# Key rows by way of DRAM and a doubled token tile by copies within SBUF, in an attention and expert kernel

## The chip, the cores and the metric

One core of one Trainium2 chip runs the kernel. The metric is device microseconds of one execution; the time before is 957.56 us, the median of three runs (956.12 to 957.58).

## The reference, cut to what matters

32 images of 224 x 224 are cut into 784 patches of 8 x 8, each embedded to 64 numbers, and 32 text tokens are appended: 816 tokens of width 64 an image. Then a single-head attention layer and a layer of 6 experts, each ahead of a layer norm and with a residual:

```python
h = tok(x)                                  # 784 patches -> 64
h = concatenate([h, txt], axis=1)           # 816 tokens
h = h + attn(layernorm(h))                  # softmax(Q K^T / 8) V, biases in Q, K, V
h = h + moe(layernorm(h))                   # top 2 of 6 experts, three 64x64 layers each
```

## The kernel before, in words

Each image's 816 tokens stand as 2 x 408 (HALF) or as 4 x 2 x 102 (ROWS = 102). The work on one image is cut into eight stages, and step s of the program runs each stage on another image, by LAG: X (patches and embedding, lag 0), E (norm 1 and query, lag 1), A (scores by key for the row maxima, lag 2), B (scores transposed, exp and the first half of the blend, lag 3), P (rest of the blend, values, residual, norm 2, lag 4), T (router, logits, expert weights, lag 5), F (experts, lag 6), R (result, lag 7). There are 39 steps: 0 to 6 fill (`fill_0` to `fill_6`), 7 to 31 are `steady`, 32 to 38 drain. In each step every engine's order is written out by hand, as a list of calls in the queue's own function; banks of PSUM are given out by the tables STEADY_USES, FILLING_USES and DRAINING_USES at the head of the program, one line for each use in the order in which TensorE fills them. Semaphores `filled` and `drained` count the uses of the eight banks.

What touches the change:
- GpSimd's `norm` and `norm_end` (L925 to L950) form the normed tokens xn. `norm` waits for the row sums of `total1` (VectorE, L2337), makes mean (L932), centred tokens xc (L934) and their squares (L937); VectorE's `variance1` (L2344) sums the squares; `norm_end` has rstd (L944) and xn (L950). For stage E xn is 102 x 1024: every token twice, the second time by ScalarE's `double1` (L1883).
- TensorE's `norm1_turned(S, h)` (L1307) transposes the doubled tokens, h = 0 and 1, four transposes each, into one bank each; so x1 (hi and lo parts, ScalarE's `high1`, L1875, and VectorE's `low1`, L2320) has all 816 tokens on rows 0 to 63 and again on rows 64 to 127. `scores` (L1161) and `query` (L1137) read each token half on its own row half; `scores_t` (L1150) reads any tile of 128 tokens on both row halves.
- TensorE's `keys_turned` (L1267) turns x1 back, in tiles of 128 tokens: 14 products with eye_pair (7 tiles, hi and lo) into two banks; ScalarE's `copy_keys` (L1897) takes them to `keys`, which `attend` (L1176) uses as weights with the exp tiles `probs`.
- SyncE's queue: `body` (L850) issues in each step the next image's 28 pixel loads (L813), the text (L820), the result's two stores (L861, L863) after a wait for `add_moe`, and, after a wait for the weights' copy, the store of the expert weights share_rows (L871), a wait for its landing, and four broadcast loads `spread` (L879), which `scale_chunk` (VectorE, L2472) reads in the next step. The image's ring has four places.

## Time and profile before

| what | us |
|---|---|
| median of three runs | 957.56 |
| the profiled execution's own time | 955.17 |
| its span | 953.4 |
| TensorE busy | 904.9 (95%) |
| VectorE busy | 741.8 (78%) |
| ScalarE busy | 506.9 (53%) |
| GpSimd busy | 414.9 (44%) |

Busy is the time in which an engine has some instruction under way; matmuls overlap one another, so the times of single groups sum to more. Mean granted TensorE clock 0.992. 56.08 MB moved by DMA in the span.

### The profile page before, as it was taken

To read this page: it belongs to the slowest core of one execution; us is meant where nothing else is said; L and a number is where in the kernel's file an instruction comes from. 1 tells how busy PE (TensorE), PEld (TensorE's weight loads), DVE (VectorE), ACT (ScalarE), POOL (GpSimd) and SP (SyncE) were. 2 spreads that over 40 slices of the span, in tenths; PEclk is the share of its full clock that TensorE was granted. 3 is DMA by queue.
4 is the path that set the end of the run, shared out by engine and by line. 5 is a ranking of instruction groups with operands and counts; after the bars stand their busy time and mean duration, and the time that the engine had idled before them with its cause. 6 is when DMAs were issued, how large, how long until landed. Compare 5 with 4: busy or idle time off the path is not lost.

```text
span 953.4 us, 22406 instructions
## 1 busy us (share of the span) xinstructions
PE 904.9 (95%) x7066; PEld 586.3 (61%) x7066; DVE 741.8 (78%) x2085; ACT 506.9 (53%) x1217; POOL 414.9 (44%) x482
## 2 busy tenths in 40 slices
PE   1389999999999999999999999999999999999997
PEld 1266656666666666666666666666766666656543
DVE  0368778888888888888888888888988888888573
ACT  0046656565555655555566555555665555555432
POOL 2246644455444544554445435544454445443220
PEclk9979999999999999999999999999999999999999
DMA  2111033333223333332233333322333332102243
GB/s 29 17 17 16 7 64 62 72 71 71 46 44 72 72 64 70 72 70 50 41 71 72 64 71 71 71 56 44 63 72 67 69 71 67 53 23 63 65 111 85
DMA packets 159886, 56.08 MB, mean 59 GB/s; under 512 B 121627, under 2 KB 159772, under 8 KB 159772
## 3 DMA queue, kind: packets, MB, share of 16 engines
q1 hardware_dynamic: 157064, 54.37, 28.6%
q8 instruction: 60, 0.98, 0.5%
q10 hardware_dynamic: 2708, 0.28, 0.2%
q14 instruction: 54, 0.44, 0.2%
HBM read 47.27 MB, written 7.31 MB: 57 GB/s over the span
## 4 chain that ended last, share of the span: by engine, by line
PE 86%; DVE 2%; DMA 1%; issue 0%; POOL 0%; ACT 0%; SPq 0%; DVEq 0%; ACTq 0%
PE work L1176 15%; PE work L1150 14%; PE work L1192 14%; PE work L1210 7%; PE work L1137 7%; PE work L1161 6%; PE work L1246 3%; PE work L1289 2%; PE work L1307 2%; PE work L1202 2%; PE work L1267 2%; PE work L1219 2%; PE work L1331 2%; PE work L1228 1%; PE work L1255 1%; PE work L1296 1%
## 5 line engine op out<-in xcount | busy, mean ns | idle before, releaser
L1814 ACT ACTIVATE probs<-work 128x408 f32<-128x408 f32 (+1 forms) x448 | 208.0, 511 | 128.8 <-PE work L1150 127.2
L2449 DVE TENSOR_REDUCE row_max<-work 128x1 f32<-128x408 f32 (+1 forms) x448 | 241.2, 574 | 13.5 <-PE work L1161 12.6
L1176 PE MATMUL work<-probs,keys 128*64 128x408 f32 x896 | 177.3, 509 | 0.0
L1192 PE MATMUL work<-act,w 128*64 128x408 f32 x768 | 158.8, 515 | 0.8 <-DVE scaled L2472 0.7
L932 POOL TENSOR_TENSOR mean<-total,one_of_d 102x8 f32<-102x8 f32 x64 | 13.2, 206 | 291.4 <-DVE total L2337 291.3
L944 POOL TENSOR_TENSOR rstd<-var,minus_half 102x8 f32<-102x8 f32 x64 | 104.8, 1638 | 50.5 <-DVE var L2346 50.4
L2472 DVE SCALAR_TENSOR_TENSOR scaled<-work,minus_b,spread 128x408 f32<-128x408 f32 x192 | 119.4, 638 | 7.0 <-PE work L1192 3.7
L1176 PEld LDWEIGHTS work<-probs,keys 128*64 128x64 f32 x896 | 62.6, 137 | 84.2 <-issue 77.7
L1827 ACT ACTIVATE act<-work 128x408 f32<-128x408 f32 x192 | 95.1, 519 | 28.0 <-PE work L1192 13.5
L2344 DVE TENSOR_REDUCE squares<-sq 102x8 f32<-102x512 f32 x64 | 43.5, 680 | 72.0 <-POOL sq L937 71.9
L1161 PE MATMUL work<-x_hi,query_hi 64*128 64x408 f32 x448 | 95.9, 398 | 3.0 <-ACT query_exact L1915 2.2
L1150 PE MATMUL work<-shifted_hi,x_hi 64*128 64x408 f32 x448 | 92.3, 404 | 1.2 <-DVE scaled L2472 0.8
L1192 PEld LDWEIGHTS work<-act,w 128*64 128x64 f32 x768 | 49.5, 136 | 66.3 <-issue 57.5
L1210 PE MATMUL work<-scaled,w 128*64 128x408 f32 x384 | 88.1, 516 | 0.2 <-DVE scaled L2472 0.2
L984 POOL TENSOR_TENSOR shifted_lo<-shifted_exact,shifted_hi 128x408 fp32r<-128x408 f32 x32 | 33.7, 1054 | 119.0 <-ACT shifted_hi L1921 119.0
L1150 PE MATMUL work<-shifted_lo,x_hi 64*128 64x408 f32 x448 | 79.9, 346 | 0.0
L1150 PE MATMUL work<-shifted_hi,x_lo 64*128 64x408 f32 x448 | 79.6, 345 | 0.0
L1161 PEld LDWEIGHTS work<-x_hi,query_hi 64*128 64x128 f32 x448 | 48.4, 188 | 44.6 <-issue 39.0
L974 POOL TENSOR_TENSOR max_diag<-ident,minus_max 128x512 fp32r<-128x512 f32 (+2 forms) x96 | 60.2, 639 | 28.3 <-DVE minus_max L2460 28.0
L950 POOL TENSOR_TENSOR xn<-xc,rstd 102x512 f32<-102x512 f32 x64 | 66.9, 1045 | 5.0
L934 POOL TENSOR_TENSOR xc<-h,mean 102x512 f32<-102x512 f32 x64 | 66.8, 1044 | 5.0
L937 POOL TENSOR_TENSOR sq<-xc 102x512 f32<-102x512 f32 x64 | 66.7, 1043 | 5.0
(154 smaller groups left out, 1653.6 us busy)
## 6 DMA issues: line engine op xcount, KB each, us to landing
spread<-share_rows SPq DMA_DIRECT2D x128, 306.0 KB, 5.4
pixels<-in_x SPq DMA_DIRECT2D x882, 7.0 KB
out<-result SPq DMA_DIRECT2D x32, 196.0 KB
share_rows<-exact_t SPq DMA_DIRECT2D x32, 19.1 KB, 1.4
h<-in_txt SPq DMA_DIRECT2D x32, 8.0 KB
out<-result SPq DMA_DIRECT2D x32, 8.0 KB
pixels<-in_x ACTq DMA_DIRECT2D x14, 7.0 KB
w<-in_L_ffn_expert_w SPq DMA_DIRECT2D x4, 48.0 KB
```

What stands on the lines that cost most here:

```text
L934: pool.tensor_tensor(groups(xc[k][:, :]), groups(x_ap), wide(mean[:, :]), ALU.subtract).then_inc(step, 1)
L944: pool.tensor_tensor(rstd[:, :], var[:, :], minus_half[0:ROWS, :], ALU.pow).then_inc(step, 1)
L950: pool.tensor_tensor(normed, groups(xc[k][:, :]), wide(rstd[:, :]), ALU.mult).then_inc(step, 1)
L1150: mm = pe.matmul(banks[h][:, 0:HALF], x1[a][rows, S.ring1("B"), tile], shifted[b][rows, S.side("B"), :], start=(i == 0), stop=(i == len(PA ...
L1161: mm = pe.matmul(banks[h][:, 0:HALF], query_hi[rows, S.side("A"), t * P:(t + 1) * P], x1[0][rows, S.ring1("A"), h * HALF:(h + 1) * HALF], ...
L1176: mm = pe.matmul(bank[h * D:(h + 1) * D, 0:HALF], keys[:, S.ring1(stage), t, :], probs[:, S.prob(stage, t), h * HALF:(h + 1) * HALF], star ...
L1192: mm = pe.matmul(bank[rows, 0:HALF], w2[:, chunk(c)[1], rows], act1[:, c % 4, :], start=True, stop=True)
L1210: pe.matmul(work[when(S, "moe").bank][h * D:(h + 1) * D, 0:HALF], w3[:, q, :], scaled[:, c, :], start=False, stop=(c >= CHUNKS - 2)).then_ ...
L1814: act.activation(probs[0:n, S.prob("B", t), h * HALF:(h + 1) * HALF], take_from(u)[0:n, 0:HALF], ACT.Exp, scale=SCALE).then_inc(drained[u. ...
L1827: act.activation(act1[:, c % 4, :], take_from(u)[:, 0:HALF], ACT.Relu).then_inc(drained[u.bank], 1)
L2449: dve.tensor_reduce(row_max[0:n, t, h:h + 1], work[u.bank][0:n, 0:HALF], AX.X, ALU.max).then_inc(drained[u.bank], 1)
L2472: dve.scalar_tensor_tensor(out=scaled[:, c, :], in0=work[u.bank][:, 0:HALF], scalar=minus_b2[:, q:q + 1], in1=spread[:, S.side("F"), c, :] ...
```

## The change

The doubled norm goes: xn1 is 102 x 512, double1, the second half of norm1_turned, keys_turned, copy_keys and eye_pair are removed (two operations fewer in `prepare`). SyncE writes the normed rows to a DRAM tensor key_rows and reads them back in tiles of 128 tokens as raw_keys; ScalarE adds 1/64 in `add_keys` and writes `keys`. `high1` and `low1` write each half of the tokens to its own row half alone; SyncE then copies the two halves of both parts to the other row half. The order of calls in each queue and the bank tables are written anew.

```diff
+        raw_keys = sb("raw_keys", [P, 2, NT, D])
+        key_rows = nc.dram_tensor("key_rows", (2, TOK, D), F32, kind="Internal").ap()
...
 def body(S):      # SyncE, after load_text(S) and ahead of the R and T parts
+                if S.runs("E"):
+                    k = S.side("E")
+                    sp.wait_ge(norm_step[1], S.count("E", 5))
+                    if S.has("E", 2):
+                        sp.wait_ge(key_rows_loaded[k], 32 * (S.image("E") // 2))
+                    for h in range(2):
+                        sp.dma_start(key_rows[k, h * HALF:(h + 1) * HALF].rearrange("(t r) d -> r t d", t=TT),
+                                     xn[1][:, :].rearrange("r (t h d) -> r t h d", t=TT, h=2)[:, :, h]
+                                     ).then_inc(key_rows_stored, 16)
+                    sp.wait_ge(key_rows_stored, 32 * S.count("E", 1))
+                    if S.has("E", 2):
+                        sp.wait_ge(keys_ready, S.count("E", 1, back=2))
+                    n = P * (NT - 1)
+                    sp.dma_start(raw_keys[:, k, 0:NT - 1, :], key_rows[k, 0:n].rearrange("(t p) d -> p t d", p=P)
+                                 ).then_inc(key_rows_loaded[k], 16)
+                    sp.dma_start(raw_keys[0:TOK - n, k, NT - 1, :], key_rows[k, n:TOK]
+                                 ).then_inc(key_rows_loaded[k], 16)
+                    j = S.ring1("E")
+                    wait_read(sp, use(S, "norm1"))
+                    if S.has("E", RING1):
+                        for h in range(2):
+                            wait_read(sp, last_use(S, "scores_t", NT - 1, h))
+                    for part in range(2):
+                        for h in range(2):
+                            cols = slice(h * HALF, (h + 1) * HALF)
+                            sp.dma_start(x1[part][(1 - h) * D:(2 - h) * D, j, cols].bitcast(F32),
+                                         x1[part][h * D:(h + 1) * D, j, cols].bitcast(F32)).then_inc(tokens_doubled[j], 16)
...
 def norm_end      # GpSimd
-                normed = xn[k][:, :].rearrange("p (g k d) -> p g k d", g=G, d=D)[:, :, 0, :]
-                pool.tensor_tensor(normed, groups(xc[k][:, :]), wide(rstd[:, :]), ALU.mult).then_inc(step, 1)
+                    if k == 1:
+                        pool.wait_ge(key_rows_stored, 32 * S.count(stage, 1, back=1))
+                pool.tensor_tensor(groups(xn[k][:, :]), groups(xc[k][:, :]), wide(rstd[:, :]), ALU.mult).then_inc(step, 1)
...
 def scores_t      # TensorE
+                        pe.wait_ge(tokens_doubled[S.ring1("B")], 64 * (S.image("B") // RING1 + 1))
 def attend
-                        for i in range(2):
-                            wait_read(pe, last_use(S, "keys", i))
+                        pe.wait_ge(keys_ready, S.count(stage, 1))
-            def keys_turned(S):
...
+            def norm1_turned(S):
                 if S.runs("E"):
-                    pe.wait_ge(norm1_doubled, S.count("E", 1))
...
+                    pe.wait_ge(norm_step[1], S.count("E", 5))
+                    turn_tokens(S, "norm1", xn[1])
...
+            def high1(S):      # ScalarE; double1 and copy_keys are gone
+                    if S.has("E", RING1):
+                        act.wait_ge(tokens_doubled[k], 64 * (S.image("E") // RING1))
+                    for h in range(2):
+                        rows = slice(h * D, (h + 1) * D)
+                        done = act.activation(x1[0][rows, k, h * HALF:(h + 1) * HALF],
+                                              take_from(u)[rows, 0:HALF], ACT.Copy, bias=1.0 / D)
+            def add_keys(S):
+                    act.wait_ge(key_rows_loaded[k], 32 * (S.image("A") // 2 + 1))
...
+                    act.activation(keys[:, S.ring1("A"), 0:NT - 1, :], raw_keys[:, k, 0:NT - 1, :], ACT.Copy,
+                                   bias=1.0 / D)
+                    act.activation(keys[0:last, S.ring1("A"), NT - 1, :], raw_keys[0:last, k, NT - 1, :], ACT.Copy,
+                                   bias=1.0 / D).then_inc(keys_ready, 1)
...
+            def low1(S):      # VectorE
+                    for h in range(2):
+                        rows = slice(h * D, (h + 1) * D)
+                        cols = slice(h * HALF, (h + 1) * HALF)
+                        done = dve.scalar_tensor_tensor(
+                            out=x1[1][rows, k, cols], in0=work[u.bank][rows, 0:HALF], scalar=1.0 / D,
+                            in1=x1[0][rows, k, cols].bitcast(F32), op0=ALU.add, op1=ALU.subtract)
```

The new order of one steady step, S left out. TensorE: attend P 3, 4, 5, expert_out R 4, 5, attend P 6, scores 0, 1, 2, scores_t 0, attn 0, 1, router, patches_turned, scores_t 1, hidden1 F 1, scores_t 2, scores 3, logits, scores 4, hidden2 0, 1, 2, scores_t 3, scores 5, scores_t 4, hidden1 F 2, scores_t 5, scores 6, norm1_turned, back, embed, hidden2 3, 4, scores_t 6, hidden1 T 0, query, expert_bias, hidden2 5, attend B 0, 1, max_over_features, norm2_turned, expert_out F 0, 1, 2, 3, attend B 2, weights_turned. (Before, weights_turned stood right after norm2_turned, with expert_out F 2, 3 and attend B 2 behind it, and expert_out F 0, 1 ahead of hidden2 5.)

VectorE: total1, variance1, row_maximum 0.0 to 2.0, attn_rows, row_maximum 2.1, routed_low, residual, row_maximum 3.0, read_logits, row_maximum 3.1, 4.0, scale_chunk 0, route 1, scale_chunk 1, row_maximum 4.1, scale_chunk 2, row_maximum 5.0, route 2, negate_max 0, row_maximum 5.1, total2, route 3, negate_max 1, row_maximum 6.0, 6.1, add_moe, low1, route 4, 5, scale_chunk 3, negate_max 2, route 6, variance2, route 7 to 13, add_bias, route 14 to 16, scale_chunk 4, route 17, 18, scale_chunk 5, route 19, shifted_sum, route 20, 21, low2.

VectorE's fill_6 now begins: total1, routed_low, variance1, row_maximum 0.0, 0.1, read_logits, route 1, attn_rows, scale_chunk 0; before it began total1, routed_low, variance1, read_logits, route 1, scale_chunk 0, attn_rows.

## Rows read from the trace of the kernel before

**Rows 1.** Windows view, one steady step: length, busy us (instructions) of each engine, clock, DMA.

```profile
core 0: us, PE busy (x) PEld busy (x) DVE busy (x) ACT busy (x) POOL busy (x), PEclk, DMA share, GB/s
473.70:500.86 27.16, 27.16 (x222) 18.07 (x220) 22.76 (x65) 15.66 (x40) 12.75 (x14) 1.00 0.31 64
```

**Rows 2.** Waits view, VectorE, the same step: us in total, times, longest.

```profile
DVE squares L2344 <- POOL sq L937: 2.8, 1, 2.8
DVE expo_sum L2397 <- ACT expo L1856: 0.6, 1, 0.6
DVE shifted_exact L2539 <- PE work L1331: 0.2, 1, 0.2
```

**Rows 3.** Timeline, VectorE, a steady step: start us, length us, instruction, idle before it.

```profile
501.45 0.68 DVE L2337 TENSOR_REDUCE total<-h 102x8 f32<-102x512 f32 x1
504.92 0.69 DVE L2344 TENSOR_REDUCE squares<-sq 102x8 f32<-102x512 f32 x1 [2.79 <-POOL sq L937]
...
513.23 0.64 DVE L2472 SCALAR_TENSOR_TENSOR scaled<-work,minus_b,spread 128x408 f32<-128x408 f32 x1
```

**Rows 4.** Timeline, GpSimd, the same stretch.

```profile
501.42 1.06 POOL L984 TENSOR_TENSOR shifted_lo<-shifted_exact,shifted_hi 128x408 fp32r<-128x408 f32 x1 [4.08 <-ACT shifted_hi L1921]
502.43 0.21 POOL L932 TENSOR_TENSOR mean<-total,one_of_d 102x8 f32<-102x8 f32 x1
502.72 1.04 POOL L934 TENSOR_TENSOR xc<-h,mean 102x512 f32<-102x512 f32 x1
503.84 1.04 POOL L937 TENSOR_TENSOR sq<-xc 102x512 f32<-102x512 f32 x1
```

**Rows 5.** Timeline, SyncE's queue, a steady step.

```profile
477.86 13.69 SPq L813 DMA_DIRECT2D pixels<-in_x  x28
491.59 0.30 SPq L820 DMA_DIRECT2D h<-in_txt  x1
493.40 0.33 SPq L861 DMA_DIRECT2D out<-result  x1
493.78 0.37 SPq L863 DMA_DIRECT2D out<-result  x1
500.93 0.33 SPq L871 DMA_DIRECT2D share_rows<-exact_t  x1
502.38 2.57 SPq L879 DMA_DIRECT2D spread<-share_rows  x4
```

**Rows 6.** Chain of waits in order of time, a steady step: start us, us on the chain.

```profile
482.13 0.59 PE work L1267 x12
...
482.83 0.11 PE work L1267
...
490.31 0.50 PE work L1307 x4
...
491.25 0.35 PE work L1307 x4
```

**Rows 7.** Groups by line, ScalarE: busy us, mean ns | idle us before.

```profile
L1883 ACT ACTIVATE xn<-xn 102x512 f32<-102x512 f32 x32 | 20.2, 632 | 11.4 <-POOL xn L950 11.4
L1897 ACT ACTIVATE keys<-work 128x256 f32<-128x256 f32 x64 | 20.1, 370 | 3.4 <-PE work L1267 3.4
```

**Rows 8.** DMA issues and the landing of spread (last line, from the tile's view).

```profile
spread<-share_rows SPq DMA_DIRECT2D x128, 306.0 KB, 5.4
share_rows<-exact_t SPq DMA_DIRECT2D x32, 19.1 KB, 1.4
...
DMA to landing us min/median/max: 3.7/5.4/6.9
```

**Rows 9.** Timeline of SyncE's queue at the end, and its last wait.

```profile
950.59 0.32 SPq L861 DMA_DIRECT2D out<-result  x1
950.96 0.37 SPq L863 DMA_DIRECT2D out<-result  x1
...
SPq L885 <- DMA out<-result: 1.6, 1, 1.6
```

**Rows 10.** Timeline, SyncE's queue, filling steps; first and last of five loads.

```profile
34.92 12.51 SPq L813 DMA_DIRECT2D pixels<-in_x  x28
...
88.59 13.27 SPq L813 DMA_DIRECT2D pixels<-in_x  x28
...
119.71 0.33 SPq L871 DMA_DIRECT2D share_rows<-exact_t  x1
```

**Rows 11.** Timeline, VectorE, step 6.

```profile
126.93 0.63 DVE L2472 SCALAR_TENSOR_TENSOR scaled<-work,minus_b,spread 128x408 f32<-128x408 f32 x1
```

More of the change, by code:

```diff
@@ L105 @@
-    ("T", ("hidden1", 0), 0),
-    ("T", ("hidden1", 1), 7),
-    ("E", ("query", 0), 2),
-    ("E", ("query", 1), 5),
-    ("F", ("hidden2", 3), 1),
-    ("B", ("blend",), 4),
-    ("F", ("hidden2", 4), 3),
-    ("F", ("moe",), 2),
-    ("F", ("hidden2", 5), 5),
-    ("A", ("shift",), 1),
-    ("P", ("norm2",), 0),
-    ("T", ("weights",), 6),
+    ("A", ("scores", 6, 1), 1),
+    ("E", ("norm1",), 7),
+    ("R", ("back",), 5),
+    ("X", ("embed",), 3),
+    ("F", ("hidden2", 3), 4),
+    ("F", ("hidden2", 4), 0),
@@ L117 @@
+    ("B", ("scores_t", 6, 0), 1),
+    ("B", ("scores_t", 6, 1), 6),
+    ("T", ("hidden1", 0), 2),
+    ("T", ("hidden1", 1), 5),
+    ("E", ("query", 0), 4),
+    ("E", ("query", 1), 7),
+    ("F", ("moe",), 1),
+    ("F", ("hidden2", 5), 6),
+    ("B", ("blend",), 4),
+    ("A", ("shift",), 2),
+    ("P", ("norm2",), 3),
+    ("T", ("weights",), 2),
 )
@@ new lines @@
+        ("B", ("scores_t", 5, 1), 0),
+        ("B", ("blend",), 4),
+        ("B", ("scores_t", 6, 0), 7),
+        ("B", ("scores_t", 6, 1), 5),
+        ("A", ("scores", 6, 0), 3),
+        ("A", ("scores", 6, 1), 0),
+        ("X", ("embed",), 2),
+        ("F", ("hidden1", 4), 1),
+        ("F", ("hidden1", 5), 7),
+        ("F", ("hidden2", 3), 3),
+        ("F", ("hidden2", 4), 1),
+        ("E", ("norm1",), 5),
+        ("A", ("shift",), 2),
+        ("T", ("hidden1", 0), 7),
+        ("T", ("hidden1", 1), 0),
@@ new lines @@
+        ("F", ("hidden2", 3), 7),
+        ("F", ("moe",), 1),
+        ("B", ("blend",), 2),
+        ("A", ("scores", 6, 0), 4),
+        ("A", ("scores", 6, 1), 5),
+        ("E", ("query", 0), 6),
+        ("E", ("query", 1), 0),
+        ("F", ("hidden2", 4), 7),
+        ("F", ("hidden2", 5), 5),
+        ("B", ("scores_t", 5, 0), 3),
+        ("B", ("scores_t", 5, 1), 6),
+        ("A", ("shift",), 4),
+        ("R", ("back",), 0),
+        ("T", ("hidden1", 0), 7),
+        ("T", ("hidden1", 1), 3),
@@ new lines @@
+    (
+        ("T", ("router",), 3),
+        ("T", ("logits",), 3),
+        ("P", ("attn", 0), 1),
+        ("P", ("attn", 1), 2),
+        ("F", ("hidden2", 0), 7),
+        ("F", ("hidden1", 2), 6),
+        ("F", ("hidden1", 3), 0),
+        ("F", ("hidden1", 4), 3),
+        ("F", ("hidden1", 5), 7),
+        ("F", ("hidden2", 1), 5),
+        ("T", ("hidden1", 0), 0),
+        ("T", ("hidden1", 1), 4),
+        ("F", ("hidden2", 2), 6),
+        ("F", ("hidden2", 3), 7),
+        ("R", ("back",), 1),
+        ("F", ("moe",), 3),
+        ("F", ("hidden2", 4), 2),
+        ("F", ("hidden2", 5), 5),
+        ("T", ("weights",), 7),
+        ("P", ("norm2",), 6),
+    ),
@@ new lines @@
+    (
+        ("T", ("router",), 4),
+        ("F", ("hidden1", 2), 0),
+        ("F", ("hidden1", 3), 2),
+        ("R", ("back",), 6),
+        ("T", ("logits",), 7),
+        ("F", ("hidden2", 0), 0),
+        ("F", ("hidden1", 4), 1),
+        ("F", ("hidden1", 5), 7),
+        ("T", ("hidden1", 0), 3),
+        ("T", ("hidden1", 1), 2),
+        ("F", ("hidden2", 1), 6),
+        ("F", ("moe",), 5),
+        ("F", ("hidden2", 2), 0),
+        ("F", ("hidden2", 3), 1),
+        ("F", ("hidden2", 4), 0),
+        ("T", ("weights",), 7),
+        ("F", ("hidden2", 5), 6),
+    ),
@@ L1319, in query @@
                         pe.wait_ge(prep_copied, 5)
-                    banks = [take(S, "query", h, after=[use(S, "norm1", 0), use(S, "norm1", 1)]) for h in range(2)]
+                    banks = [take(S, "query", h, after=[use(S, "norm1")]) for h in range(2)]
                     on_row_tiles(banks, score_w, 0,
@@ L1556, in steady @@
                 norm2_turned(S)
-                weights_turned(S)
+                expert_out(S, "F", 0)
+                expert_out(S, "F", 1)
                 expert_out(S, "F", 2)
@@ L1615, in drain_1 @@
                 attend(S, "P", 4)
-                expert_out(S, "R", 4)
+                attend(S, "P", 5)
                 scores(S, 0)
```

1621 lines of the change are left out of this document (720 added, 901 removed).

## The prediction

> **What bounds the kernel now.** First the busy time of each engine over one steady step: the step lasts 27.16 us, TensorE is busy for all of it, VectorE for 22.76, ScalarE for 15.66, GpSimd for 12.75, at the full granted clock [rows 1]. One step works on parts of eight images, and 25 of the 39 steps (7 to 31) are steady, so a microsecond in the steady step is 25 in the result. Second, what VectorE waits for in that step: three waits, 2.8 + 0.6 + 0.2 us [rows 2]. Of its 4.4 idle us the other 0.8 is the short gaps between dependent route operations. So VectorE needs 22.76 + 0.8, some 23.55 us without waits, and the 2.8 is no slack: `steady` calls total1 and variance1 with nothing between them, and GpSimd's mean, centring and square lie between the two [rows 3, 4]. The change keeps that pair together. Third, SyncE's queue: it issues 28 pixel loads (13.69 us), text, two stores of the result, one store of weights, four spreads, and stands idle from 491.9 to 493.4 and from 494.15 to 500.93 [rows 5]; 1.5 + 6.75 leaves 18.9 us of a step in use. Three queues are therefore full or near full: TensorE 27.16, VectorE 26.3 with its forced wait, SyncE 18.9.
>
> **Removed from TensorE.** (a) keys_turned, 14 products. The chain of the step shows 12 of them in 0.59 us and one more in 0.11, mixed with the two products of scores 3 [rows 6]; with the last one 0.8 us. (b) norm1_turned's second half: the two halves cost 0.50 and 0.35 us [rows 6]; 0.4. Together 1.2 us of each step. The new order also puts weights_turned, a full-width product, between the column-tiled products attend B 2 and attend P 3, and norm2_turned next to expert_out; the same kind of first product after another kind costs 0.50 against 0.35 in those rows, so I add back 0.15 at one such place and stay at 26.1 us as TensorE's floor (26.0 to 26.3).
>
> **Removed and added on ScalarE, VectorE, GpSimd.** ScalarE loses double1 (632 ns) and two key copies (370 ns each) and gains add_keys, two copies of 128x384 and 48x64, at most the 740 ns removed [rows 7]; it has 11.5 us free, so this is nothing, and would show only as a late exp. High1 and low1 stay two operations each, on half the rows and the same 408 columns: no gain and no loss in VectorE's 23.55. GpSimd's new wait for the previous image's key store is met a step earlier.
>
> **VectorE in the new step.** Its forced wait can shrink a little: GpSimd's mean began at 502.43, just after shifted_lo, though total1 was done at 502.13 [rows 3, 4]; after the change scale_chunk 5 no longer stands between shifted_sum and total1, so GpSimd is not freed earlier against it. 0.21 + 1.04 + 1.04 and the hops are 2.5. So 23.55 + 2.5 = 26.05, and some of the waits for expo and shift (0.8 now) will remain. Both engines thus have a floor of about 26.1 where before TensorE alone had one 0.8 to 1.1 above the other, and each makes the other wait: I take 26.5 us a step, ends 26.1 and 27.0. Gain 0.66 x 25 = 16.5 us.
>
> **Added on SyncE: part E.** Behind load_text and ahead of the result's stores the queue issues two key stores, WAITS until both have landed, issues two loads, waits for low1, and issues four copies within SBUF. Behind that wait stand the four copies, the result's stores, the weights' store, the spreads and the next 28 pixel loads. Issue of two loads: 0.33 to 0.37 each, 0.75; four copies at the 0.33 of share_rows, which also has one run per row, 1.5 [rows 5]. The store's landing is in no row of before. The nearest: share_rows (19 KB) lands in 1.4 us, spreads (306 KB) in 3.7 to 6.9 [rows 8]; the last result store, 196 KB in pieces of 512 B, was issued at 950.59, the next at 950.96, and SyncE waited 1.6 us after it, so 2.3 from issue to landing [rows 9]. The two key stores are 104 KB each with as many pieces (408, of 256 B). Low end, both side by side: 0.4 + 2.3 = 2.7. High end, as the slowest spread: 6.9. I take two result stores one behind the other, 2.3 + 1.9 = 4.2, as it is the nearest in kind. Part E: 4.2 + 0.75 + 1.5 + 0.05 = 6.5 us (5.0 to 9.2).
>
> The Trainium skill (DMA: Bandwidth & Descriptors, "Why a DMA increments its semaphore by 16 and not by 1") lets a transfer run on the largest number of engines up to 16 that divides its slowest dimension, so 102 rows would go on 6 engines and 98 on 14; no row here counts engines. By that rule the packets of a key store take 14/6 of a result store's, and as an estimate by this page the landing would be nearer 5 than 4.2.
>
> In steady state this is covered: 18.9 + 6.5 = 25.4 us of 26.5. It costs nothing there, and the cover is 1.1 us. The weights' product moves to the step's end, so the spreads come about 1.4 us later in it; before, they were issued from 502.38 to 504.95 and landed within 5.4 us in the median [rows 5, 8], near 510, and scale_chunk 0 came at 513.23 [rows 3]: the 3 us of cover become 1.5.
>
> **In the filling steps it is not covered.** There SyncE runs without a pause: loads of images 2 to 6 from 34.92 to 101.86, five of 12.4 to 13.3 us, 64.2 together [rows 10], and it could run ahead because nothing in its queue waited for the norm. Then the first weights' store went at 119.71 [rows 10] and the first scale_chunk at 126.93, with every spread only just landed [rows 11]. Now bodies 1 to 5 each hold one part E: 34.9 + 64.2 + 5 x 0.35 of text = 100.9, plus 5 x 6.5 = 133.4. The first spread is 13.7 us late; VectorE stops in fill_6 at scale_chunk 0 with the row maxima behind it, and TensorE then has no banks. About 2 us are regained as two row maxima and attn_rows now stand before that chunk. Loss 11.7 us.
>
> **Draining steps.** No loads and no part E after step 32; two steps lose keys_turned, one the second norm1 half: 2 us gained.
>
> **Sum.** -16.5 + 11.7 - 2 = -6.8 us. The profiled execution took 955.17 us (span 953.4), 2.4 below the median of 957.56; so 948.4 for a like execution and 950.8 against the median. Forecast 950.
>
> **Rivals.**
> (A) Forecast, 0.45: step 26.5, filling late by 9 to 13 us, and 0.2 either way in the step: 942 to 957, 950.
> (B) Store side by side, and TensorE alone sets the step, 0.16: 26.1 x 25 gives -26.5; part E of 5.0 makes the filling 5 x 5.0 - 20.8 = +4.2; less 2: -24, 933.5. For it: TensorE never idles in the step before and the order was written out anew. Against: VectorE's floor of 26.05 leaves nothing for waits.
> (C) SyncE becomes the bound, 0.24, slower. The step is then 18.9 + E, and the whole is 25 x (18.9 + E - 27.16) + 5E - 22.8. It is above 26.5 from E = 7.6, and the sum passes zero at 7.6 to 7.7. The place is the wait for key_rows_stored; the signs are idle SyncE there and VectorE waiting for spreads in each step. At E = 8.5: +6 + 19.7, 983. For it: 256 B pieces, and 102 rows divide badly. Against: the result store's 2.3. By the same page of the Trainium skill (Specifications) transfers below 512 B are read, modified and written; no row tells 256 B from 512 B pieces, and by that rule E would be nearer 8 than 6.5.
> (D) The coupling eats the step's gain, 0.15: step 27.0, -4 + 11.7 - 2 = +5.7, 963. For it: a new order of three queues with floors so near each other; against: VectorE had 0.8 of waits to give.
> That the change does not do what it says is not in question: products and copies are gone from the program, and no other work replaces them on TensorE.
>
> **How the numbers follow.** A measurement of this kernel can tell about 0.2% (1.9 us) from no change. A gives faster 0.39 of its 0.45, the rest same; B is faster; C slower but for 0.02; D same 0.04, slower 0.09, faster 0.02. Faster 0.57, same 0.12, slower 0.31. The range leaves out the upper part of C (E above 8.2) and the lower part of B: 933 to 976; the forecast's own is 942 to 957.
>
> **What the changed profile would show.** TensorE records down by 18 per step; a steady step of 26.5 (26.1 to 27.0) with TensorE idle now and then for row_max or scaled; VectorE's wait for the square still 2.5 to 2.8; SyncE's wait for key_rows at 3 to 4 us; part E 6.5 between text and the result's stores; the first share_rows store near 133 and the first scaled near 140 instead of 119.7 and 126.9. I am wrong if the first share_rows store stays below 124, if the step is 27 or more, or if SyncE no longer waits for weights in a step.

## The result and the profile after

The changed kernel takes 973.89 us (median of four runs, 966.86 to 975.1) against 957.57 for the kernel before on the same chip: a ratio of 1.016, 95% interval 1.0134 to 1.0186. It is 16.3 us slower. The profiled execution took 973.15 us, span 971.1. The forecast was 950 us, a gain.

The stores of the shares (share_rows) are a good clock for this kernel, as SyncE issues one for each image: store 0 ends the filling, stores 6 to 26 lie in steady steps. Their issue times, from the timeline of SyncE's queue in each profile, show where the time went:

| us | before | after | forecast |
|---|---|---|---|
| store 0 | 119.7 | 138.2 | 133.4 |
| store 6 | 283.4 | 302.2 | |
| mean step, store 6 to 26 | 27.17 | 27.14 | 26.5 |
| store 26 to the end of the span | 126.6 | 126.2 | 124.6 |

So the whole loss is made before store 6 (18.8 us), and the steady step, which was to pay for it, is as long as it was. (Landing, below, is the time from a transfer's issue until its data are there.) One steady step of after, windows view (as [rows 1]; it begins at weights_turned's product):

```profile
core 0: us, PE busy (x) PEld busy (x) DVE busy (x) ACT busy (x) POOL busy (x), PEclk, DMA share, GB/s
491.67:518.46 26.79, 26.74 (x204) 16.45 (x203) 22.79 (x64) 15.48 (x37) 12.79 (x15) 1.00 0.46 92
```

TensorE has 18 products fewer, as forecast, and is full. An undisturbed step is 26.8, not 27.14, and this one is. From store to store the distances range from 25.9 to 28.3 us; before, nearly all were within 0.1 of 27.17. What disturbs them is in SyncE's waits over the whole execution (engine, line, releaser: us in total, times, longest):

```profile
SPq L848 <- DMA key_rows<-xn: 82.3, 32, 3.2
...
SPq L886 <- DMA share_rows<-exact_t: 39.5, 32, 2.6
SPq L878 <- ACT exact_t L1842: 27.5, 9, 10.7
```

The last line is the wait for the weights, in which SyncE is ahead of the work. In the same view of before it was 204.1 us in 31 waits, the idle time of [rows 5]. Now the view has it 9 times in 32 images: in the other 23 the weights were ready and the queue was not. The timeline of SyncE's queue for one cycle shows how it is filled:

```profile
492.70 0.32 SPq L878 DMA_DIRECT2D share_rows<-exact_t  x1
494.39 2.63 SPq L886 DMA_DIRECT2D spread<-share_rows  x4
497.07 13.85 SPq L793 DMA_DIRECT2D pixels<-in_x  x28
...
511.37 0.79 SPq L841 DMA_DIRECT2D key_rows<-xn  x2
514.81 0.38 SPq L848 DMA_DIRECT2D raw_keys<-key_rows  x1
515.23 1.10 SPq L850 DMA_DIRECT2D raw_keys<-key_rows  x1
516.44 1.14 SPq L860 DMA_DIRECT2D x_hi<-x_hi  x2
517.62 1.25 SPq L860 DMA_DIRECT2D x_lo<-x_lo  x2
518.91 0.58 SPq L868 DMA_DIRECT2D out<-result  x1
519.53 0.41 SPq L870 DMA_DIRECT2D out<-result  x1
520.38 0.32 SPq L878 DMA_DIRECT2D share_rows<-exact_t  x1
```

From one share_rows to the next are 27.68 us. The only gaps are two waits for a landing (1.4 behind share_rows, 2.6 behind the key stores) and 0.4 ahead of the last line, where the weights had been ready since 519.0. Part E takes 518.91 - 511.37 = 7.54. Here L850 took 1.10, in other steps 0.54; 7.0 without that. Over the 19 cycles with pixel loads from store 6 on, and without its waits for the weights, SyncE needs 27.0 us in the mean, in single cycles 25.2 to 28.3; TensorE needs 26.8. The step is now one of them, now the other, and a short cycle does not make good for a long one. How the lateness reaches TensorE shows in 6 of these steps; of one of them, first VectorE's timeline, then TensorE's:

```profile
613.08 0.64 DVE L2423 SCALAR_TENSOR_TENSOR scaled<-work,minus_b,spread 128x408 f32<-128x408 f32 x1 [1.73 <-PE work L1170]
614.27 0.45 PE L1159 MATMUL work<-shifted_hi,x_hi 64*128 64x408 f32 x2 [1.69 <-DVE row_max L2400]
```

Behind the late scaled stands a row maximum, and TensorE waits for that one: 6.3 us in the six steps, near the 20 x 0.35 by which the mean lies above 26.79. The view names a product of TensorE as what ended the wait of scaled, but scaled does not read it (L1170 belongs to scores); the four spreads were issued from 603.66 to 605.7 and the slowest landed after 7.3 us, so the last one near 613.0. That it was the spread is inferred from these times.

In the filling the same queue, its first and its last part E ahead of store 0, and the first scale_chunk on VectorE, which [rows 11] had at 126.93:

```profile
34.94 12.57 SPq L793 DMA_DIRECT2D pixels<-in_x  x28
...
47.90 0.82 SPq L841 DMA_DIRECT2D key_rows<-xn  x2
51.36 0.39 SPq L848 DMA_DIRECT2D raw_keys<-key_rows  x1
...
54.88 7.13 SPq L793 DMA_DIRECT2D pixels<-in_x  x16
...
131.26 0.79 SPq L841 DMA_DIRECT2D key_rows<-xn  x2
...
138.22 0.58 SPq L878 DMA_DIRECT2D share_rows<-exact_t  x1
```

```profile
145.67 0.64 DVE L2423 SCALAR_TENSOR_TENSOR scaled<-work,minus_b,spread 128x408 f32<-128x408 f32 x1 [4.16 <-DMA spread<-share_rows]
```

47.90 to 54.88 and 131.26 to 138.22: part E is 7.0 us in both, 3.4 of it from the first key store's issue to the landing of the second. VectorE waits 4.16 for the spreads.

### The profile page after: what moved, and what is told of

Its sections match the earlier page's. It is cut to its first block, busy times and chain, and to the rows that moved or that the text cites. A ratio compares the mean times of both kernels' runs of the same rounds, so it can differ in the third digit from the quotient of the medians.

```text
span 971.1 us, 21521 instructions
## 1 busy us (share of the span) xinstructions
PE 897.8 (92%) x6490; PEld 543.0 (56%) x6490; DVE 745.4 (77%) x2083; ACT 499.9 (51%) x1185; POOL 416.3 (43%) x482
## 4 chain that ended last, share of the span: by engine, by line
PE 78%; SPq 12%; DMA 4%; issue 2%; DVE 2%; ACT 0%; DVEq 0%; ACTq 0%
PE work L1184 14%; PE work L1159 14%; PE work L1200 14%; SPq L793 8%; PE work L1218 7%; PE work L1145 7%; PE work L1170 5%; PE work L1254 3%; PE work L1291 2%; PE work L1210 2%; PE work L1284 2%; DMA spread<-share_rows 2%; PE work L1227 2%; PE work L1320 2%; DMA key_rows<-xn 2%
## 5 line engine op out<-in xcount | busy, mean ns | idle before, releaser
L2423 DVE SCALAR_TENSOR_TENSOR scaled<-work,minus_b,spread 128x408 f32<-128x408 f32 x192 | 121.6, 636 | 24.5 <-DMA spread<-share_rows 10.2
L1159 PE MATMUL work<-shifted_hi,x_hi 64*128 64x408 f32 x448 | 96.1, 422 | 9.7 <-DVE row_max L2400 7.9
L1170 PE MATMUL work<-x_hi,query_hi 64*128 64x408 f32 x448 | 81.3, 400 | 9.0 <-ACT query_exact L1890 4.5
L1218 PE MATMUL work<-scaled,w 128*64 128x408 f32 x384 | 82.6, 515 | 1.3 <-DVE scaled L2423 1.3
L1159 PEld LDWEIGHTS work<-shifted_hi,x_hi 64*128 64x128 f32 x448 | 44.9, 189 | 67.4 <-issue 44.6
L1200 PEld LDWEIGHTS work<-act,w 128*64 128x64 f32 x768 | 45.0, 136 | 60.0 <-issue 24.9
L1170 PEld LDWEIGHTS work<-x_hi,query_hi 64*128 64x128 f32 x448 | 42.4, 194 | 37.9 <-issue 28.2
```

The lines of the kernel that those rows point to most:

```text
L1159: mm = pe.matmul(banks[h][:, 0:HALF], x1[a][rows, S.ring1("B"), tile], shifted[b][rows, S.side("B"), :], start=(i == 0), stop=(i == len(PA ...
L1170: mm = pe.matmul(banks[h][:, 0:HALF], query_hi[rows, S.side("A"), t * P:(t + 1) * P], x1[0][rows, S.ring1("A"), h * HALF:(h + 1) * HALF], ...
L1200: mm = pe.matmul(bank[rows, 0:HALF], w2[:, chunk(c)[1], rows], act1[:, c % 4, :], start=True, stop=True)
L1218: pe.matmul(work[when(S, "moe").bank][h * D:(h + 1) * D, 0:HALF], w3[:, q, :], scaled[:, c, :], start=False, stop=(c >= CHUNKS - 2)).then_ ...
L2423: dve.scalar_tensor_tensor(out=scaled[:, c, :], in0=work[u.bank][:, 0:HALF], scalar=minus_b2[:, q:q + 1], in1=spread[:, S.side("F"), c, :] ...
```

## Experiments

The theories, as the expectations name them. **Q**: SyncE's queue is the cause, in the filling by its length and in the steady steps by the wait for the key stores' landing, behind which everything else stands. **V**: in the old order of calls VectorE's own cycle is as long as TensorE's, so that products taken from TensorE alone bring nothing. **O**, formed after the first eight runs: the new order of the filling steps costs by itself. Where the expectations speak of step 6, store 6 is meant. Ratios are to runs of the kernel before on the same chip; the 17 kernels stand in one table, with the stores' times of issue in us and the mean step from store 6 to 26:

| kernel | median us | ratio, interval | store 0 | store 6 | mean step |
|---|---|---|---|---|---|
| b_plus_e | 979.6 | 1.0255, 1.0226 to 1.0284 | 138.4 | 307.0 | 27.13 |
| b_no_keys | 954.38 | 0.9975, 0.9966 to 0.9985 | 120.1 | 283.4 | 27.14 |
| a_no_wait | 985.61 | 1.0317, 1.0291 to 1.0343 | 129.4 | 297.6 | 26.79 |
| a_on_act | 1011.93 | 1.0585, 1.056 to 1.061 | 134.5 | 304.5 | 28.28 |
| a_copies_first | 958.81 | 1.0021, 1.0012 to 1.0031 | 131.8 | 294.8 | 26.79 |
| a_pool | 988.97 | 1.0342, 1.0322 to 1.0361 | 139.5 | 308.1 | 26.99 |
| b_no_keys_v | 1029.68 | 1.0762, 1.0746 to 1.0778 | 119.3 | 297.7 | 30.18 |
| b_v | 1031.49 | 1.0781, 1.0765 to 1.0796 | 120.0 | 298.5 | 30.19 |
| a_old_fill | 956.23 | 1.0005, 0.9992 to 1.0018 | 125.6 | 291.9 | 26.79 |
| a_old_fill_e | 974.7 | 1.0185, 1.0168 to 1.0203 | 136.8 | 303.6 | 27.12 |
| b_plus_e_cf | 965.92 | 1.0101, 1.0088 to 1.0114 | 127.9 | 293.3 | 27.20 |
| a_old_order | 975.6 | 1.0199, 1.0186 to 1.0213 | 126.0 | 292.8 | 27.48 |
| a_old_fill_px7 | 962.02 | 1.0045, 1.0029 to 1.0061 | 132.9 | 299.3 | 26.79 |
| a_old_fill_px14 | 976.42 | 1.0218, 1.0193 to 1.0243 | 150.6 | 318.2 | 26.79 |
| a_copies_first_px7 | 963.43 | 1.0073, 1.0056 to 1.0091 | 136.8 | 298.2 | 26.81 |
| a_late_loads | 956.99 | 1.0004, 0.9991 to 1.0018 | 125.0 | 290.6 | 26.88 |
| a_fill_no_keys | 950.49 | 0.9937, 0.9924 to 0.995 | 121.7 | 286.1 | 26.81 |

**One half of the change at a time.** b_plus_e is the kernel before with part E added on SyncE, into memory that nobody reads (stores, wait and loads as in the change):

```diff
 def body(S):
...
+                if S.runs("E"):
...
+                            sp.dma_start(copied[(1 - h) * D:(2 - h) * D, to],
+                                         x1[part][h * D:(h + 1) * D, j, cols].bitcast(F32)).then_inc(tokens_doubled, 16)
```

> The kernel before, unchanged in its products, with a part E like the change's added to SyncE's queue at the same place (key stores, the wait for their landing, two loads, the wait for low1, four copies within SBUF into a tile that nobody reads). Theory Q (SyncE's queue costs the time, in the filling steps): the first share_rows store goes from 119.7 to about 138, the steady step stays 27.16 as 18.9 + 7.0 still fits in it, so 957.6 + 18 = 975 us. Rival P (the new order on TensorE and VectorE costs the time): nothing of that is in here, so 958 to 961.

Store 0 came at 138.4 and the time at 979.6: part E alone, with all the old work and all the old order, makes the change's whole delay and more (store 6 at 307.0, 23.6 us late, the time 4.6 above the theory's). TensorE doesn't read the copies here, so the delay needs no wait of TensorE for them. The steady mean stayed at 27.13 with steps from 25.6 to 28.5, the jitter of after.

b_no_keys removes instead of adding:

```diff
-                keys_turned(S)
-                copy_keys(S, 0)
-                copy_keys(S, 1)
```

> The kernel before without keys_turned and copy_keys; attend's keys are a constant, so the key rows are left out of the computation. It prices the 14 products in the old order. If they are worth what the chain showed (0.8 us of each of about 32 steps), 957.6 - 25 = 932 us, or 937 where VectorE's floor of 26.3 takes over. If products in a full TensorE step are worth only what the whole change gave in an undisturbed steady step (27.16 to 26.8), 946 us.

Missed: 14 products less a step and the step is 27.14. TensorE was busy for 26.68 of it. TensorE's timeline, at the place where keys_turned stood (compare [rows 6], 482.13 to 482.94), has the whole of the missing 0.46 us, in brackets with what ended it:

```profile
481.53 0.35 PE L1145 MATMUL work<-x_hi,query_hi 64*128 64x408 f32 x2
482.17 0.46 PE L1145 MATMUL work<-x_hi,query_hi 64*128 64x408 f32 x2 [0.29 <-DVE routed L2439]
482.57 0.53 PE L1210 MATMUL work<-router,routed 128*102 128x24 f32 x4
483.27 0.45 PE L1134 MATMUL work<-shifted_hi,x_hi 64*128 64x408 f32 x2 [0.17 <-DVE row_max L2407]
```

and the chain of waits passes there through VectorE:

```profile
480.18 0.74 DVE attn L2456 x2
...
481.44 0.58 DVE routed L2439
482.02 0.03 issue
482.05 1.08 DVE row_max L2407 x2
```

In the kernel before, the fourteen products filled the time in which TensorE would have waited for VectorE. The chain of [rows 6] gave their length, and not what their absence would bring. That is V at one place.

b_v and b_no_keys_v were to prove V by filling VectorE's wait of 2.8 us [rows 2] with three row maxima:

```diff
                 total1(S)
-                variance1(S)
                 row_maximum(S, 0, 0)
                 row_maximum(S, 0, 1)
                 row_maximum(S, 1, 0)
+                variance1(S)
```

> The kernel before with only that move on VectorE, all products in place. Theory V: TensorE's own work is 27.16, so nothing is gained: 955 to 958. If VectorE alone had set the step: 940.

> The kernel before without keys_turned and copy_keys (as in b_no_keys: the key rows are a constant and left out), and in steady VectorE takes row_maximum 0.0, 0.1 and 1.0 between total1 and variance1. Theory V (b_no_keys kept its step of 27.1 because VectorE's program, 23.5 of work and 3.6 of waits, is itself 27.1 long, so TensorE's missing 0.8 us bring nothing): with the 2.8 us wait filled the step falls to TensorE's own 26.35 and the time to 954 - 25 x 0.75 = 935 us. Rival (something else holds 27.1, the products are hidden or the step is held by ScalarE): 950 to 956.

Both missed: 30.2 us a step. The waits view of b_v for one step:

```profile
DVE row_max L2449 <- PE work L1161: 3.6, 1, 3.6
```

The row maxima now stand ahead of variance1 and wait 3.6 us for scores that TensorE writes later, and GpSimd's next work waits for the variance. The move didn't fill the wait, it replaced it by a longer one. It says nothing for or against V. TensorE's granted clock was 0.95 from 298 to 902 us of b_v, against 1.00 in the steady steps of before, so a part of the 3 us goes with the lower clock.

**The wait taken away.** a_no_wait has the key loads of the previous image at the head of SyncE's next body, so that nobody stands behind the landing:

```diff
 def body(S):
+                if S.runs("A"):
+                    k = S.side("A")
+                    sp.wait_ge(key_rows_stored, 32 * S.count("A", 1))
...
+                    sp.dma_start(raw_keys[:, k, 0:NT - 1, :], key_rows[k, 0:n].rearrange("(t p) d -> p t d", p=P)
+                                 ).then_inc(key_rows_loaded[k], 16)
...
                 if Step(S.at + 1).runs("X"):
                     load_image(Step(S.at + 1))
```

> The changed kernel with the two key loads moved to the head of the next body on SyncE, so that SyncE no longer waits for the landing of the key stores (2.7 us a step). Theory Q: the first share_rows store comes 5 x 2.7 = 13.5 us earlier, SyncE's cycle falls from about 27 to 24.3 us and all steady steps become 26.8, together -13.5 - 9 = 951 us. Rival P: 972 to 974.

The steady part held: all steps are 26.8 but for one of 26.96. Store 0 came 8.8 us sooner and not 13.5. The time is 985.6 all the same, since a late key load hits ScalarE where add_keys stands early in its list (waits view, ScalarE):

```profile
ACT keys L1873 <- DMA raw_keys<-key_rows: 62.8, 28, 11.5
```

Two of these waits, 7.7 and 11.5 us, lie in the first draining steps (844 and 882 us), and store 26 to the end of the span took 146.9 us instead of 126.2. a_on_act issues the whole of part E from ScalarE's queue (the loads at the head of a step, the stores ahead of high1, the copies at the end), a_pool the key stores and loads from GpSimd's (the loads ahead of norm1_end, the stores behind it). The store in a_on_act, and in a_pool with pool for act:

```diff
-                        sp.dma_start(key_rows[k, h * HALF:(h + 1) * HALF].rearrange("(t r) d -> r t d", t=TT),
...
+                        act.dma_start(key_rows[k, h * HALF:(h + 1) * HALF].rearrange("(t r) d -> r t d", t=TT),
+                                      xn[1][:, :].rearrange("r (t h d) -> r t h d", t=TT, h=2)[:, :, h]
+                                      ).then_inc(key_rows_stored, 16)
```

> The changed kernel with all of part E issued from ScalarE's queue: key stores ahead of high1, key loads at the head of the next step, the four copies at the step's end. Theory Q: the first share_rows store is back near 120 and SyncE's cycle is 19 us; steady steps 26.8: 974 - 18 - 9 = 947 us, a few more if ScalarE's 4.5 us of issuing hold up exps. Rival P: 970 or more.

> The changed kernel with key stores and key loads issued from GpSimd's queue, the stores right behind xn and the loads of the image before behind the squares; the four copies stay on SyncE (2.4 us). Theory Q: SyncE's cycle is 21.4, the first share_rows store comes 5 x 4.6 = 23 us earlier, so it is held by the route again: 974 - 18 - 9 = 947 us if GpSimd issues four transfers in its 14 idle us without delaying mean or rstd; where it delays rstd, VectorE's cycle grows and steady steps pass 27: 965.

Both missed. On ScalarE a DMA takes the queue about as long as on SyncE; timeline of a_on_act:

```profile
503.64 1.15 ACTq L1851 DMA_DIRECT2D x_hi<-x_hi  x2
504.82 1.26 ACTq L1851 DMA_DIRECT2D x_lo<-x_lo  x2
506.18 0.55 ACTq L1836 DMA_DIRECT2D raw_keys<-key_rows  x1
506.77 0.76 ACTq L1838 DMA_DIRECT2D raw_keys<-key_rows  x1
507.63 0.51 ACT L1790 ACTIVATE moe_t<-work 128x408 f32<-128x408 f32 x1 [3.54 <-PE work L1143]
```

For 3.9 us ScalarE, busy for half of a step only, issues DMAs and can't copy moe_t, and TensorE waits 0.7 for that; the step is 28.3. In a_pool the filling was no shorter (139.5) and the tail longer (138.2 us from store 26 to the end). In the filling SyncE's queue was no longer full in these two: ahead of store 0 it waits 22.0 us for low1 in a_pool, and 13.8 for the weights in a_on_act. So store 0 can come that late without it; how much of this is the moved issues and how much the new order, no run separates. An engine with idle time is not a free queue: what counts is what stands behind the issue in its list.

**The wait moved behind the copies.** a_copies_first changes the order inside part E and nothing else; the two key loads move with their wait:

```diff
                                      ).then_inc(key_rows_stored, 16)
-                    sp.wait_ge(key_rows_stored, 32 * S.count("E", 1))
...
                     j = S.ring1("E")
                     wait_read(sp, use(S, "norm1"))
...
+                    sp.wait_ge(key_rows_stored, 32 * S.count("E", 1))
...
```

> The changed kernel with part E in another order on SyncE: key stores, wait for low1, the four copies, and only then the wait for the stores' landing and the two key loads, so that the copies' 2.4 us of issuing cover the landing. SyncE has all of part E, about 4.4 us instead of 7.0. Theory Q (SyncE's queue holds the filling steps and, at 27, the steady ones): first share_rows store near 125, steady steps all 26.8, and no stall in the draining steps: 974 - 13 - 9 = 952 us. Rival (what was gained in a_no_wait's steady steps came from the loads being late, not from the wait): 968 or more.

The steps became 26.8, all of them, and the kernel 15 us faster than the change. The filling gained less than the theory said: store 0 at 131.8 and not near 125, the time 958.8 and not 952. Its SyncE waits again for the weights, as in before:

```profile
SPq L878 <- ACT exact_t L1842: 88.3, 30, 10.7
```

It is still 0.2% slower than before; the filling (store 6 at 294.8 against 283.4) eats the steady gain of 0.38 x 25 = 9.5 us.

**Order of the lists.** In a_old_fill the filling steps have before's lists and banks again, in a_old_fill_e too but with the change's own order in part E; b_plus_e_cf is b_plus_e with the copies first; a_old_order has before's lists everywhere. One place of many in a_old_fill, TensorE's list of a filling step:

```diff
-                patches_turned(S)
-                scores(S, 1)
-                scores_t(S, 1)
...
+                scores(S, 1)
+                patches_turned(S)
+                scores_t(S, 1)
```

> The changed kernel with the copies ahead of the key loads' wait, and in the filling steps the orders of the kernel before (its lists of all engines and its banks, without the products and copies that the change removes; the addition to the key rows stands at the end of ScalarE's list in each filling step). Theory O (the new filling order costs by itself: the shift's products of step 3 came at 106.9 with the copies first and at 97.0 in the kernel before, and patches of step 3 at 76.4 against 66.7): they come by 98 to 101 here, the first store of the shares at 122 to 126 (131.8 with the copies first), steady steps stay 26.8, the time is 949 to 954. Rival Q (only SyncE's queue delays the filling): first store at 131, about 958.

> As a_old_fill, but with the key rows' and copies' block on SyncE in the change's own order (stores, wait, loads, copies). Theory that two causes stand side by side, SyncE's queue and the filling order, each nearly enough alone: first store of the shares at 136 to 139, since the kernel before with the same block had 138.4, steady mean 27.1, 971 to 976, no better than the change. Rival (the order alone is the change's delay): first store at 125 to 130, 960 to 966.

> The kernel before with the block of key stores, loads and copies added into memory that nobody reads, as b_plus_e (979.6 us, first store 138.4), but with the copies ahead of the wait for the stores' landing. Theory Q: SyncE stands some 2.4 + 3 us less in each filling step: first store at 125 to 130, steady steps 27.1 to 27.2, 961 to 969. Rival: the two waits' sum is what counts wherever it stands: first store 136 or later, over 975.

> The changed kernel with the copies ahead of the wait, and all lists and banks of the kernel before (filling, steady and draining), without the products and copies that the change removes. It tells what the new steady order is worth, apart from the products that are gone. Theory V (in the old order VectorE's cycle of 27.1 holds the step, as in b_no_keys, where the products of the keys were gone and the step stayed 27.14): steady steps 27.0 to 27.2, the time some 7 to 9 us over a_old_fill. Rival P (the products that are gone, those of the norm's second half too, are the gain of 0.36 a step): steady steps 26.7 to 26.8 or less, the time that of a_old_fill within 2 us.

O was right for store 0 (125.6) and wrong for the time: at store 6 the old order is only 2.9 us ahead of the new one (291.9 against 294.8), and the median gained 2.6, not 5 or more. With the change's own part E the old filling order gains nothing (303.6 against 302.2). The profiled execution of a_old_fill took 960.17, 4 over its median, so its tail of 130.0 us is not to be read. Q was right both times: 11.7 us at store 6 between a_old_fill_e and a_old_fill, 13.7 between b_plus_e and b_plus_e_cf, by the place of one wait and the two loads behind it.

a_old_order is the one that tells about the steady step, and both of its theories missed low. The same products are gone as in a_old_fill, whose steady lists are new, and its step is 27.48, not 26.79 and not 27.1. The windows view gives 26.74 us of busy TensorE in its 27.50, and 26.79 in 26.79 for a_old_fill. In the chain of waits of a_old_order the step passes through VectorE as in b_no_keys, and a second time through ScalarE and VectorE:

```profile
491.59 0.74 DVE attn L2449 x2
492.33 0.49 DVE row_max L2400
...
501.21 0.77 ACT act L1800 x2
...
503.67 0.60 DVE x_lo L2271
504.27 0.14 issue
504.40 1.39 PE work L1145 x12
```

So in the old order fewer products leave TensorE idle. The new order is worth 0.69 us a step, and only with it do the missing products count.

**What is left of the filling.** With both mends store 6 is 8.5 us late. The three px kernels issue 7 or 14 of the 28 pixel loads of images 2 to 6 from ScalarE's queue; in its lists fill_1 to fill_5:

```diff
                 patches_copy(S)
+                last_pixels(Step(S.at + 1), range(BAND // 2))
...
+                last_pixels(Step(S.at + 1), range(BAND // 2, BAND))
                 query_copy(S, 1)
```

> As a_old_fill (956.2 us, first store of the shares 125.6, step 6 at 291.9), but 7 of the 28 pixel loads of images 2 to 6 are issued from ScalarE's queue. Theory (SyncE's issue time is the rest: 4.9 us in each filling step, of which 7 loads at 0.44 give back 3.1): first store at 121 to 123, step 6 at 287 to 289, 951 to 954 us. Rival (the copies' way to the scores, or ScalarE's own added 3 us of issue, is what counts): step 6 stays at 291 or comes later, 956 or over.

> As a_old_fill_px7 with 14 of the 28 pixel loads on ScalarE's queue. Theory: SyncE's block of 4.9 us is more than made up by 6.2, first store at 119 to 122, step 6 at 284 to 287, 948 to 952 us, if ScalarE has room for 6 us more in steps that it is 60% busy. Rival: ScalarE's issues stand ahead of the exponentials, so TensorE's attend waits: step 6 at 290 or later, 955 or over.

> The change with the copies ahead of the wait (958.8 us, first store 131.8, step 6 at 294.8) and 7 of the 28 pixel loads of images 2 to 6 on ScalarE's queue, in the change's own filling order. Theory (the new order has TensorE wait for pixels that come by SyncE's queue, so both mend each other): first store at 127 to 129, step 6 at 290 to 292, 954 to 956. Rival (the new order's loss lies in its own waits and not in SyncE's queue): first store stays at 131 or over, 958 to 960.

All three theories missed; the bounds of the first two rivals held (step 6 later, over 956 and 955). The loads come late from a ScalarE that waits for other things first. TensorE, timeline of a_old_fill_px7:

```profile
71.78 0.92 PE L1273 MATMUL work<-ident,pixels 98*128 98x98 f32 x4 [5.37 <-DMA pixels<-in_x]
```

They don't tell what SyncE's issue time costs, as the delay only moved to another queue. a_fill_no_keys does it by removal, and a_late_loads moves the key loads into SyncE's wait for the shares' landing. First a_fill_no_keys, then a_late_loads:

```diff
+                    real = S.image("E") >= 5
...
-                    for h in range(2):
+                    for h in range(2 if real else 0):
```

```diff
                                  ).then_inc(exact_stored, 16)
+                    if S.runs("E"):
+                        load_keys(S)
                     sp.wait_ge(exact_stored, 16 * S.count("T", 1))
```

> As a_old_fill, but images 0 to 4 have no key stores and no key loads (their key rows are a constant); everything else is as it was, the four copies too. SyncE issues 2.0 us less in each of the filling steps up to the first store. Theory (SyncE's issue time is the rest): the first store at 118 to 121, step 6 at 285 to 288, 949 to 953 us. Rival (what holds the filling now is the wait of the second half's scores for the copies): the first store at 124 to 126, 955 or over.

> As a_old_fill (956.2 us, first store of the shares 125.6, its spreads from 128.2, step 6 at 291.9), but the two key loads stand behind the shares' store and ahead of the wait for its landing, where SyncE stood 1.4 to 2.6 us with nothing to do. Theory (SyncE's issue time of the block is on the way): the first store comes 1.3 us sooner (124 to 124.5), the spreads some 1 us sooner, step 6 at 290.5 to 291, steady steps 26.8, 954.5 to 955.5 us. Rival (no part of the rest): unchanged within 0.5 us.

Without the key stores and loads of five images, store 6 stands at 286.1 and the time at 950.49: 5.8 of the 8.5 us go with two stores and two loads a step, in a queue that has no gap in these steps. The timeline of a_old_fill's SyncE in such a step:

```profile
83.69 0.79 SPq L841 DMA_DIRECT2D key_rows<-xn  x2
84.52 1.27 SPq L852 DMA_DIRECT2D x_hi<-x_hi  x2
85.83 1.24 SPq L852 DMA_DIRECT2D x_lo<-x_lo  x2
87.17 0.54 SPq L858 DMA_DIRECT2D raw_keys<-key_rows  x1
87.75 0.62 SPq L860 DMA_DIRECT2D raw_keys<-key_rows  x1
88.42 12.49 SPq L793 DMA_DIRECT2D pixels<-in_x  x28
```

These are 2.0 us of issue in each of five steps, and yet store 0 came only 3.9 us sooner: in a_fill_no_keys SyncE has gaps again, three waits for low1 ahead of the copies, 7.5 us in all, and its queue is no longer what holds store 0. The other 2.7 us are left, by subtraction, to the copies and to that wait ahead of them; no run took the copies away. a_late_loads had store 0 earlier by 0.6 and store 6 by 1.3 us (the latter as its theory said), and the same time as a_old_fill within the intervals; a few of its steady steps were 27.1 to 27.5. For the time it is inconclusive. No version that computes the whole result beats the kernel before; the two best are equal to it. A kernel that fills by before's products and goes over to the DRAM round trip in the steady steps wasn't tried.

## Why the prediction was wrong

The sum was -16.5 (steady) + 11.7 (filling) - 2 (draining). Measured, by the first table: +18.8 up to store 6 (the first steady steps lie in it), 20 x (27.14 - 27.17) = -0.6 up to store 26, and -0.4 behind it. Their sum, 17.8, is the 17.7 us between the two spans.

**The step that failed** is "In steady state this is covered: 18.9 + 6.5 = 25.4 us of 26.5". Both terms were small. Everything on SyncE outside part E is 19.7 us in the mean of the 19 cycles, not 18.9, and 27.68 - 7.54 = 20.1 in the cycle shown: the result's stores 1.5 with their gaps for 0.75, the shares' landing 1.7 for 1.45, and more such pieces. The 18.9 was no slip of reading. The cycles of before have 18.9 in the mean too (17.8 to 19.9), and those of a_copies_first, whose queue has idle time again, 19.0. In the queue without idle time the same work took 0.8 longer; why, no run shows. Part E is 7.0 undisturbed and 7.3 in the mean, up to 8.4, not 6.5. Of the cover of 1.1 us in a step of 26.5 nothing was left, and single cycles scatter by more than that. The total of 27.0, in single cycles up to 28.3, lies above TensorE's 26.8. That is rival C, with its place (the wait for key_rows_stored) and its sign (idle SyncE there) as told. Only VectorE's share of the sign was smaller: it waits for late spreads in 6 of the 19 steps (0.3 to 1.7 us, with the reservation made above), not in each. C's own sum had the base of 18.9 too; with 19.7 its threshold for E would have been 6.8 and not 7.6, below the 7.3 measured.

**The step of 26.5** was also wrong, by 0.3: an undisturbed step is 26.79. TensorE's floor is not 26.1. Of the 1.2 us of removed products 1.1 are gone (0.81 of keys_turned, 0.26 of norm1_turned), but about 0.7 comes back. In the timelines, from one start to the next, attend takes 5.15 where it took 4.99, hidden2 4.59 for 4.31, scores 2.01 for 1.90, scores_t 4.49 for 4.38, each summed over a step. For attend and hidden2 it is the order: in a_old_order they take 4.98 and 4.33. I had added back 0.15 at one place. VectorE's floor of 26.05 did not bind in the new order. So even with SyncE mended the gain was 0.38 a step and not 0.66: 9.5 us for 16.5.

**The filling**: store 0 was forecast at 133.4 and came at 138.2. Five blocks of part E, four of 6.9 to 7.0 and one of 8.1, give 3.3 of these 4.8 us, the loads between them 1.5. The mechanism was right: from 35 to 139 us SyncE waits for nothing but the landing of the key stores, 12.9 us in five waits. TensorE's granted clock fell as well, to 0.83 from 80 to 120 us and 0.91 from 120 to 160, where before had 1.00 (and 0.83 from 40 to 80), with TensorE idle for longer (busy for 32.3 of the 40 us from 80 on, 39.0 in before). That can't have moved store 0, as SyncE waited for no engine ahead of it. The loss did not shrink afterwards: 18.5 us late at store 0, 18.8 at store 6, where I had taken 13.7 and given 2 back. It is made up thus, in us at store 6, each from a pair of runs: 11.7 the key stores' landing waited for ahead of the copies (a_old_fill_e less a_old_fill), 5.8 the issue of key stores and loads (a_old_fill less a_fill_no_keys), 2.7 the rest (the copies and the wait ahead of them), and -1.4 the new order (after less a_old_fill_e): 18.8. Five idle waits of 2.6 us make 13, near the 11.7: over half of the loss was a queue that stood still, and not work. Up to store 0 the length of the queue suffices, and b_plus_e has the delay with copies that TensorE doesn't read; whether late copies add to it in the change, no run separates.

**The draining** was to give 2 us and gave 0.4; no run was made for it, and the cause is open.

**The landing.** Between 2.7 and 6.9 I took 4.2; it is 3.4 from the first issue. This part of E was too long, the issue of the loads and copies too short: 7.0 - 3.4 = 3.6 for 2.3, as the copies took 0.55 to 0.63 each and not share_rows' 0.33. The estimate from the rule for the number of engines (the Trainium skill, DMA: Bandwidth & Descriptors, "Why a DMA increments its semaphore by 16 and not by 1") had put the landing near 5; the trace does not bear that price out here. The Trainium skill (DMA: Bandwidth & Descriptors, Specifications) has read-modify-write below 512 B, and the estimate made from that had E nearer 8; measured are 7.0, and no run changed the size of the pieces.

**What held**: 18 products fewer a step, ScalarE and GpSimd at no cost, VectorE's forced wait (2.6), the direction of the filling, and that SyncE's wait for the weights is the sign to watch: it is gone for 23 of 32 images.

## What to carry to other kernels

Before work goes to a queue, add up that queue's whole cycle as it will be, gap-free, with landings at their slow values. A cover of 1.1 us out of 26.5 is none where single cycles need from 25.2 to 28.3. Between a store and the wait for its landing put the issues that need neither: here the four copies ahead of that wait were worth 15 us of 974. And the products taken from the full TensorE brought their time here only with the order of the lists made anew: b_no_keys gained 0.25% and a_old_order lost 2%, with the same or more products gone.

## What the runs showed of the hardware

- The issue of one DMA occupies the issuing queue for 0.33 to 0.63 us by its shape: 0.33 share_rows, 0.4 key_rows, 0.39 a pixel load (0.44 from one to the next), 0.55 to 0.63 a copy within SBUF, 0.61 a spread. Copies take the same on ScalarE; the two key loads took 0.55 and 0.74 there and 0.38 and 0.54 on SyncE in after. GpSimd took 0.92 and 0.56 for them.
- On SyncE the same instruction sometimes takes 0.6 to 1.4 us longer (L850 0.54, 1.10 and 1.70; the two x_hi copies 1.15 and 2.54). The page of after lists a DMA queue of kind "instruction" with 55 packets of 0.90 MB in all. That these are the pauses is my reading and was not tested; with no cover left, they can lengthen a step.
- Two key stores of 102 KB land 3.4 us after the first one's issue, a copy in 2.2 us in the median, raw_keys in 2.4:

```profile
key_rows<-xn SPq DMA_DIRECT2D x64, 102.0 KB
x_hi<-x_hi SPq DMA_DIRECT2D x64, 102.0 KB, 2.2
x_lo<-x_lo SPq DMA_DIRECT2D x64, 102.0 KB, 2.2
...
raw_keys<-key_rows SPq DMA_DIRECT2D x32, 192.0 KB, 2.4
```

- DMA's mean share rises from 0.31 to 0.46 in a steady step; the spreads land in 5.4 us in the median as before [rows 8], share_rows in 1.7 for 1.4. In a_no_wait the key loads follow right behind the four spreads and land in 6.7 us in the median, not in 2.4; whether the spreads are the cause was not tested.
